# A fused MetaFormer layer: the router product in split float32r parts, and one normalisation product moved from GpSimd to VectorE

## What was changed

- Router: the product is made from z3_hi and z3_lo, per tile of 128 tokens: z3_hi is the stationary operand and a 16-column float32r tile `rout_parts` (hi and lo of the router weights) is moved; then z3_lo is stationary and the 8 hi columns are moved, into the first 8 of those columns. The logits come out with tokens on partitions. `z3_full` and its copy on ScalarE go; TensorE waits for z3_lo ahead of the router. VectorE adds the two halves with a tensor_reduce in place of the 32x32-block transpose.
- `centred` = (x_tok - mean) * g0: made on VectorE by four scalar_tensor_tensor at the end of the step, after the last `weigh`, in place of two 128x512 tensor_tensor on GpSimd.
- Turn of z3 comes after the first value tile, turn of z2 after the second (before: ahead of the first, and after the first).
- Top-2 arithmetic on VectorE: the indices are copied to float32 first, the probabilities take two small operations, the one-hot compare two.

```diff
@@ -47,7 +47,7 @@
 
 
 X, T0, T1, X1 = range(4)
-Z2_TURN = 0
+Z3_TURN, Z2_TURN = 0, 1
 
 SCALAR_TILE = 1
 
@@ -126,7 +126,7 @@
         less_over_c = sb("less_over_c", [P, P])
         minus_half = sb("minus_half", [P, 3, TILES])
         eps_rows = sb("eps_rows", [P, 4, TILES])
-        expert_ids = sb("expert_ids", [P, TILES * 2, E])
+        expert_ids = sb("expert_ids", [P, 2, E])
         g0_row = sb("g0_row", [P, C])
         b0_row = sb("b0_row", [P, C])
         cols = sb("cols", [P, 5])
@@ -137,6 +137,7 @@
         mix_lo = sb("mix_lo", [P, HID], F32R)
         exp_hi = sb("exp_hi", [P, E * C], F32R)
         exp_lo = sb("exp_lo", [P, E * C], F32R)
+        rout_parts = sb("rout_parts", [P, 2 * E], F32R)
 
         whiten = sb("whiten", [P, C])
         keyrecep = sb("keyrecep", [P, HID + C])
@@ -148,7 +149,7 @@
         scaled = sb("scaled", [P, HID + C])
         full = sb("full", [P, HID + C])
         full_exp = sb("full_exp", [P, E * C])
-        full_rout = sb("full_rout", [P, BLOCK])
+        full_rout = sb("full_rout", [P, E])
 
 
         x_in = sb("x_in", [P, SLOTS, TOKENS])
@@ -158,7 +159,6 @@
         neg_mean = sb("neg_mean", [P, 4, TILES])
         rstd = sb("rstd", [P, 4, TILES])
         shift = sb("shift", [P, 4, TILES])
-        less_mean = sb("less_mean", [P, TILES, C])
         centred = sb("centred", [P, TILES, C])
         t0 = sb("t0", [P, SLOTS, TILES, C])
         z1 = sb("z1", [P, TILES, C])
@@ -174,14 +174,14 @@
         gated_kv = sb("gated_kv", [P, TOKENS])
         x1 = sb("x1", [P, UNROLL, TILES, C])
         z3 = sb("z3", [P, TILES, C])
-        z3_full = sb("z3_full", [P, TOKENS])
         z3_hi = sb("z3_hi", [P, TOKENS], F32R)
         z3_lo = sb("z3_lo", [P, TOKENS], F32R)
-        logits = sb("logits", [P, TILES, BLOCK])
+        logits = sb("logits", [P, TILES, E])
         top_logit = sb("top_logit", [P, TILES, 8])
         top_index = sb("top_index", [P, TILES, 8], U32)
-        logit_gap = sb("logit_gap", [P, TILES, 2])
-        gap_tanh = sb("gap_tanh", [P, TILES, 2])
+        top_id = sb("top_id", [P, TILES, 2])
+        logit_gap = sb("logit_gap", [P, TILES])
+        gap_tanh = sb("gap_tanh", [P, TILES])
         top_prob = sb("top_prob", [P, TILES, 2])
         one_hot = sb("one_hot", [P, TILES, 2, E])
         gates = sb("gates", [P, TILES, E])
@@ -212,7 +212,7 @@
 
         x_tok_ready, z1_ready, silu_ready, z2_ready, z2_hi_ready = (
             sem(n) for n in ("x_tok_ready", "z1_ready", "silu_ready", "z2_ready", "z2_hi_ready"))
-        z2_full_ready, z3_full_ready = sem("z2_full_ready"), sem("z3_full_ready")
+        z2_full_ready = sem("z2_full_ready")
         relu_ready, squared_ready = sem("relu_ready"), sem("squared_ready")
         gate_ready, z3_ready, z3_hi_ready, gap_tanh_ready, y_ready = (
             sem(n) for n in ("gate_ready", "z3_ready", "z3_hi_ready", "gap_tanh_ready", "y_ready"))
@@ -225,14 +225,14 @@
             sem(n) for n in ("centred_ready", "t0_ready", "t1_ready", "z2_lo_ready"))
         gated_kv_ready, x1_ready, z3_lo_ready = (sem(n) for n in ("gated_kv_ready", "x1_ready", "z3_lo_ready"))
         logits_ready = sem("logits_ready")
-        top_logit_ready, top_index_ready, logit_gap_ready, top_prob_ready, one_hot_ready, one_hot_weighted, gates_ready = (
-            sem(n) for n in ("top_logit_ready", "top_index_ready", "logit_gap_ready", "top_prob_ready",
+        top_logit_ready, top_index_ready, logit_gap_ready, top_id_ready, top_prob_ready, one_hot_ready, one_hot_weighted, gates_ready = (
+            sem(n) for n in ("top_logit_ready", "top_index_ready", "logit_gap_ready", "top_id_ready", "top_prob_ready",
                              "one_hot_ready", "one_hot_weighted", "gates_ready"))
         weighted_ready = sem("weighted_ready")
 
         rstd_t_ready, shift_t_ready = sem("rstd_t_ready"), sem("shift_t_ready")
         rstd_x1_ready, shift_x1_ready = sem("rstd_x1_ready"), sem("shift_x1_ready")
-        carried_ready, less_mean_ready = sem("carried_ready"), sem("less_mean_ready")
+        carried_ready = sem("carried_ready")
         halves_added, quarters_added, experts_added = (
             sem(n) for n in ("halves_added", "quarters_added", "experts_added"))
         y_sum_ready = sem("y_sum_ready")
@@ -284,10 +284,6 @@
         def block_order(t):
 
             return t.rearrange("p (j t a) -> p t j a", j=QUADS, t=TILES)
-
-        def tokens_of(t, j):
-
-            return t[:].rearrange("c (t j r) -> c j t r", t=TILES, j=QUADS)[:, j]
 
         def lasts(place):
 
@@ -425,12 +421,6 @@
             def step(s, q):
                 k = q % SLOTS
 
-                g = s - 4
-                if live(g):
-                    wait_for(pe, z3_ready, g)
-                    wait_for(pe, silu_ready, s - 2)
-                    turn(turn_b, lambda t: z3[:, t, :], z3_turned)
-
                 g = s - 3
                 if live(g):
                     wait_for(pe, squared_ready, g, HB)
@@ -445,6 +435,12 @@
                         if t == TILES - 1:
                             last.then_inc(value_done, 1)
 
+                    g = s - 4
+                    if t == Z3_TURN and live(g):
+                        wait_for(pe, z3_ready, g)
+                        wait_for(pe, silu_ready, s - 2)
+                        turn(turn_b, lambda t: z3[:, t, :], z3_turned)
+
                     g = s - 2
                     if t == Z2_TURN and live(g):
                         wait_for(pe, z2_ready, g)
@@ -453,14 +449,16 @@
 
                 g = s - 4
                 if live(g):
-                    wait_for(pe, z3_full_ready, g)
+                    wait_for(pe, z3_lo_ready, g)
                     if live(s - 5):
                         wait_weighted(pe, s - 5, 3)
                     else:
                         wait_for(pe, relu_ready, s - 3, HB)
-                    for j in range(QUADS):
-                        last = pe.matmul(hidden[1][j * BLOCK:(j + 1) * BLOCK, 0:P], full_rout[:], tokens_of(z3_full, j),
-                                         start=True, stop=True, tile_position=(0, j * BLOCK))
+                    for t in range(TILES):
+
+                        tok, both_parts = slice(t * P, (t + 1) * P), hidden[1][:, t * 2 * E:(t + 1) * 2 * E]
+                        pe.matmul(both_parts, z3_hi[:, tok], rout_parts[:], start=True, stop=False)
+                        last = pe.matmul(both_parts[:, 0:E], z3_lo[:, tok], rout_parts[:, 0:E], start=False, stop=True)
                     last.then_inc(router_done, 1)
 
                 g = s - 1
@@ -520,7 +518,6 @@
 
                 g = s - 4
                 if live(g):
-                    wait_for(pe, z3_lo_ready, g)
                     for c in range(CHUNKS):
                         t, h = divmod(c, 2)
 
@@ -565,8 +562,6 @@
                     wait_for(act, z3_turned, g)
                     wait_for(act, experts_done, g - 1, CHUNKS)
                     act.activation(z3_hi[:], turn_b[:], ACT.Identity, bias=1.0).then_inc(z3_hi_ready, 1)
-                    wait_for(act, router_done, g - 1)
-                    act.activation(z3_full[:], turn_b[:], ACT.Identity, bias=1.0).then_inc(z3_full_ready, 1)
 
                 g = s - 2
                 if live(g):
@@ -681,15 +676,18 @@
                 for h, means in enumerate(expert_means):
                     part = slice(h * TOKENS, (h + 1) * TOKENS)
                     dve.tensor_tensor(full_exp[:, part], means[:], raw_exp[:, part], ALU.add)
-                dve.tensor_tensor(full_rout[:, 0:E], rout_means, raw_rout[:], ALU.add).then_inc(full_ready, 1)
+                dve.tensor_tensor(full_rout[:], rout_means, raw_rout[:], ALU.add).then_inc(full_ready, 1)
 
             def prepare_experts():
 
                 dve.wait_ge(full_ready, 2)
                 dve.wait_ge(weights_split, 1)
-                dve.tensor_copy(exp_hi[:], full_exp[:]).then_inc(weights_hi_ready, 1)
+                dve.tensor_copy(exp_hi[:], full_exp[:])
+                dve.tensor_copy(rout_parts[:, 0:E], full_rout[:]).then_inc(weights_hi_ready, 1)
                 dve.wait_ge(weights_hi_ready, 2)
-                dve.tensor_tensor(exp_lo[:], full_exp[:], exp_hi[:].bitcast(F32), ALU.subtract).then_inc(weights_split, 1)
+                dve.tensor_tensor(exp_lo[:], full_exp[:], exp_hi[:].bitcast(F32), ALU.subtract)
+                dve.tensor_tensor(rout_parts[:, E:], full_rout[:], rout_parts[:, 0:E].bitcast(F32), ALU.subtract
+                                  ).then_inc(weights_split, 1)
 
             def pair_statistics(src, row, pairs=range(TILES // 2)):
 
@@ -711,6 +709,13 @@
                 dve.wait_ge(x_loaded[k], load_count(g, k))
                 wait_for(dve, carried_ready, g - UNROLL, 16)
                 dve.transpose(x_tok[:, q].rearrange("p t (j r) -> p t j r", r=BLOCK), block_order(x_in[:, k, :])).then_inc(x_tok_ready, 1)
+
+            def make_centred(g, q):
+                dve.wait_ge(rstd_t_ready, count(g))
```

(42 more changed lines are left out.)

## The program it belongs to

```python
def _ln(x, g, b):                      # over the 128 channels
    mu = jnp.mean(x, axis=-1, keepdims=True)
    var = jnp.mean(jnp.square(x - mu), axis=-1, keepdims=True)
    return (x - mu) * jax.lax.rsqrt(var + EPS) * g + b

def _block(x, ...):                    # L0_conv; tokens are independent
    t = _ln(t, ln0_g, ln0_b)
    y1 = _ln(t, ln1_g, ln1_b)
    t = t + (sigmoid(y1) * y1) @ W_out.T
    y2 = _ln(t, ln2_g, ln2_b)
    wht = y2 @ W_whiten.T
    k = square(relu(wht @ W_key.T))
    return t + sigmoid(wht @ W_recep.T) * (k @ W_value.T)

def _L0_ffn_ref(x, router_w, router_b, expert_w, expert_b):   # 8 experts, top 2
    router_probs = softmax(x @ router_w + router_b)
    top_p, top_i = jax.lax.top_k(router_probs, 2)
    top_p = top_p / sum(top_p)
    expert_out = einsum('bnd,edc->bnec', x, expert_w) + expert_b
    return sum over the two of top_p * expert_out[top_i]

x = x + _block(_ln_c(x)) + (the same of the transposed image, transposed back)   # both halves are equal
t = tokens of x
t = t + _L0_ffn_ref(_ln_t(t))
```

## The kernel as it stood

| | |
|---|---|
| time, median of 3 runs (range) | 2071.82 us (2070.8 to 2075.59) |
| profiled execution: time / span | 2071.82 / 2070.0 us |
| busy: TensorE (matmul) / its weight loads | 2018.0 (97%) / 1757.6 us (85%) |
| busy: VectorE / ScalarE / GpSimd | 1759.3 (85%) / 1838.4 (89%) / 1408.7 us (68%) |
| granted TensorE clock, mean | 0.994 |
| `less_mean` and `centred` on GpSimd, one each per step | 1.041 and 1.288 us |
| `z3_full` on ScalarE, one per step | 0.632 us |
| GpSimd's longest wait (L899, for an accumulating DMA) | 448.6 us over 126 |
| transpose of the logits / one-hot compare on VectorE | 0.309 / 0.219 us |

### One profiled run, no edit

One profiled execution on the slowest core, in us unless ns is written; L12 is line 12 of the kernel. 1 busy time (PEld: TensorE's weight loads), 2 busy tenths in 40 slices (PEclk: granted clock), 3 DMA queues, 4 the chain that ended last, 5 costly groups with the idle time before them and its releaser, 6 DMA issues.

```text
span 2070.0 us, 48939 instructions
## 1 busy us (share of the span) xinstructions
PE 2018.0 (97%) x13404; PEld 1757.6 (85%) x13404; DVE 1759.3 (85%) x5650; ACT 1838.4 (89%) x4484; POOL 1408.7 (68%) x1810
## 2 busy tenths in 40 slices
PE   3999999999999999999999999999999999999998
PEld 2888888888888888888888888888888888888886
DVE  4788888888888888888888888888888888888875
ACT  3899999999999999999999999999999999999884
POOL 3467767767767767767767767767767767767652
PEclk8999999999999999999999999999999999999999
DMA  2389999999999999999999999999999999999887
GB/s 69 67 171 188 185 189 184 184 188 187 183 188 185 183 189 185 183 189 184 184 188 186 182 189 185 182 189 187 182 188 186 183 189 186 179 185 189 172 158 143
DMA packets 241032, 366.88 MB, mean 177 GB/s; under 512 B 27363, under 2 KB 159715, under 8 KB 224868
## 3 DMA queue, kind: packets, MB, share of 16 engines
q0 software_dynamic: 91008, 297.84, 77.1%
q1 hardware_dynamic: 149988, 68.63, 13.3%
HBM read 35.01 MB, written 33.55 MB: 33 GB/s over the span
## 4 chain that ended last, share of the span: by engine, by line
PE 86%; DMA 4%; POOL 4%; issue 2%; ACT 2%; DVE 1%; SPq 0%; POOLq 0%; ACTq 0%; DVEq 0%
PE psum L443 20%; PE psum L382 15%; PE psum L380 15%; PE psum L381 15%; PE psum L414 8%; PE psum L500 5%; PE psum L508 5%; DMA weighted<-weighted 4%; PE psum L462 2%; POOL rstd L919 1%; ACT z L556 1%; POOL weighted L878 1%; POOL centred L871 0%; POOL rstd L909 0%; POOL less_mean L868 0%
## 5 line engine op out<-in xcount | busy, mean ns | idle before, releaser
L443 PE MATMUL psum<-wvalue,squared 128*128 128x128 f32 x4096 | 501.0, 276 | 0.7 <-ACT squared L604 0.5
L443 PEld LDWEIGHTS psum<-wvalue,squared 128*128 128x128 f32 x4096 | 479.2, 192 | 1.2 <-ACT squared L604 0.7
L825 DVE TENSOR_TENSOR weighted<-psum,gates 128x1024 f32<-128x1024 f32 x384 | 452.1, 1204 | 13.1 <-PE psum L382 13.0
L878 POOL DMA_DIRECT2D weighted<-weighted x378 | 439.2, 1270 | 2.9 <-issue 2.8
L556 ACT ACTIVATE z<-t,shift,rstd 128x128 f32<-128x128 f32 x1024 | 424.6, 508 | 14.2 <-POOL shift L922 11.4
L380 PE MATMUL psum<-exp_hi,z_hi 128*128 128x512 f32 x1024 | 416.2, 406 | 3.7 <-ACT relu L599 2.0
L382 PE MATMUL psum<-exp_hi,z_lo 128*128 128x512 f32 x1024 | 405.4, 396 | 0.0
L381 PE MATMUL psum<-exp_lo,z_hi 128*128 128x512 f32 x1024 | 404.6, 395 | 0.0
L919 POOL TENSOR_TENSOR rstd<-var_eps,minus_half 128x12 f32<-128x12 f32 (+1 forms) x129 | 290.3, 2250 | 91.0 <-DVE var_eps L707 90.6
L899 POOL TENSOR_TENSOR paced<-minus_half 128x1 f32<-128x1 f32 x132 | 25.4, 194 | 448.6 <-DMA weighted<-weighted 448.6
L599 ACT ACTIVATE relu<-psum 128x512 f32<-128x512 f32 x512 | 304.5, 595 | 15.3 <-PE psum L382 2.9
(11 more groups left out here) (96 smaller groups left out, 3939.8 us busy)
## 6 DMA issues: line engine op xcount, KB each, us to landing
weighted<-weighted POOLq DMA_DIRECT2D x126, 1024.0 KB, 10.1
weighted<-weighted POOLq DMA_DIRECT2D x126, 512.0 KB, 5.7
x_in<-in_x SPq DMA_DIRECT2D x512, 64.0 KB, 2.0
t<-x_tok POOLq DMA_DIRECT2D x128, 256.0 KB, 6.0
out<-y_out SPq DMA_DIRECT2D x512, 64.0 KB, 2.8
weighted<-weighted POOLq DMA_DIRECT2D x126, 256.0 KB, 7.2
weighted<-x POOLq DMA_DIRECT2D x126, 256.0 KB, 3.8
raw_exp<-in_expert_w SPq DMA_DIRECT2D x1, 512.0 KB
```

The source lines that it names most:

```text
L443: last = pe.matmul(value[:, t * C:(t + 1) * C], squared[:, j, t * P:(t + 1) * P], wvalue[:, j, :], start=(j == 0), stop=(j == HB - 1))
L825: dve.tensor_tensor(weighted[:, q, :, t * C:(t + 1) * C], expert_pairs[t % PAIRS].rearrange("p (e c) -> p e c", e=E), gates[:, t, :].unsqu ...
L878: pool.dma_start(weighted[:, slot, 0:n].rearrange("p e t -> p (e t)"), weighted[:, slot, n:2 * n].rearrange("p e t -> p (e t)"), accum_op= ...
```

## Timing with the edit

The edit cost 2.2% of the run time.

| | before | after |
|---|---|---|
| time, median of 4 runs (range) | 2071.49 us (2070.8 to 2075.59) | 2118.89 us (2116.75 to 2119.61) |
| span of the profiled execution | 2070.0 us | 2117.3 us |

The change makes the kernel slower: the ratio is 1.0223, 95% interval 1.0205 to 1.0241, or +47.4 us.

What follows compares the result with a forecast made beforehand. The prediction took TensorE to bound the steady loop: 2072 us before, plus 36 us for the router's new form over 128 steps, minus 6 us in the fill, gave 2102 us, with a range of 2066 to 2145 us.

Steps and rivals of the forecast that it cites:

- TensorE alone bounds the loop: Steady loop, 400 to 1000 us: TensorE busy all 600 us, so work taken from ScalarE and GpSimd buys nothing.
- Both prices of that term: Router on TensorE: 0.36 us before, eight matmuls at 0.08 us (0.64 us) after; +36 us over 128 steps.
- the risk on the high side: Router: 0.11 us per matmul plus a short stall on z3_lo, giving a time above 2140 us.
- the sum: Whole kernel: 2072 us before, +36 for the router, -6 in the fill, giving 2102 us.
- VectorE just fits: Steady step: VectorE's added 1.1 and 0.25 us should fit its 1.9 us idle per step; no stall counted for z3_lo.
- The fill saves 6 us: Fill: the shorter path to centred saves about 1.2 us in each of some five steps, -6 us.
- The other side: Router costs the same, matmuls near 0.045 us; fill and drain save up to 12 us: 2060 us; chance of faster 0.14.

## Looking back

### Why the prediction was right, and which of its terms were off

The forecast was 2102 us, 30 more than before; measured were 2118.89 us, 47 more. The direction and the cause were right, and the sizes were not.

**TensorE alone bounds the loop, so that work taken from ScalarE and GpSimd buys nothing there: right.** TensorE was busy in all of the 600 us between 400 and 1000 us, before and after. GpSimd lost two operations of 2.33 us per step and ScalarE one of 0.63, and the steady step still grew from 15.546 to 15.985 us.

**The main cause is the form of the router product on TensorE.** Before, it was a float32 matmul in four 32-column blocks that ran side by side; now it is eight float32r matmuls, each with a full 128-column weight load for 16 or 8 moved columns. A spare copy of the old form, put into the kernel before, made its steady step 0.55 us longer; a spare copy of the new form in the same place made it 0.89 us longer. One for the other is 0.35 us of the 0.44 us by which the step grew, about four fifths. In total times the spares added 63.9 and 109.4 us; their difference of 45.5 us comes nearer to the measured 47.4 than the steps do, and that is partly luck.

**Both prices of that term were too low, and the errors partly cancelled.** The prediction took 0.08 us for each new matmul, halfway between the old router's 0.045 and the turns' 0.11 us. It is 0.11 us: 0.89 to 0.91 us per step and not 0.64. A turn's 0.11 us had looked as if its 128 moved columns might be most of it. They are not needed: in the spare copy of the new form, with 64 columns moved in place of 16 and 8 the pace stayed 0.11 us, with weights 64 columns wide it was 0.06 us. The width of the weight sets the price. For the old router the prediction took 0.36 us, the distance from its first matmul to the next instruction. The stretch ahead of it already holds 0.1 us more than its matmuls need. In the kernel before, 24 value records stand there:

```profile
1001.97 2.84 PE L443 MATMUL psum<-wvalue,squared 128*128 128x128 f32 x24
```

They take 2.77 us up to the router at 1004.74 us, and 2.68 us in the chain of waits. A spare copy between value tiles cost 0.55 us of a steady step. So the exchange cost 0.35 us per step where 0.28 was forecast. The same error of the old price is why the risk on the high side, 0.11 us per matmul and a time above 2140 us, had the right matmul and the wrong time.

**What the sum left out.** The other 0.09 us of the step's growth are not the router's form. About 0.03 us came with `centred` on VectorE: z3_lo, which the router now needs, ended 0.14 us ahead of the router's first matmul, against 1.3 us with `centred` on GpSimd. About 0.05 us are in the key and expert products, whose matmuls are the same as before; their cause stays open. The step grew by 0.44 us in all, and not by 0.28.

**VectorE just fits: right to within 0.03 us per step.** Its work grew from 527 to 564 us in 600, by 1.38 us per step (1.35 forecast), and it found room because the wait ahead of the x_tok transpose shrank from 114.0 to 6.4 us, as GpSimd issued the releasing DMA earlier. z3_lo came about as TensorE arrived; the profile shows one wait for it, of 1.5 us, in the whole run. With `centred` moved to VectorE in the kernel before, and nothing else, the time fell to 2066.49 us from 2073.34. With `centred` given back to GpSimd in the kernel after, it was 2120.32 us, no better than the whole change. Neither direction shows VectorE as a cause of the loss.

**The fill saves 6 us: not as told.** With `centred` alone moved, the value product near 400 us stood at 396.02 us, against 395.88 before, so the fill saved nothing there. The gain came at the other end: 5.9 us in the drain, the last steps, where the chain had run through GpSimd and its accumulating DMAs. In the whole change, 128 steps at 0.44 us would be 56 us and 47.4 were measured, 9 us less. Most of that is no gain of the shorter path. With the spare copies, and with `centred` given back to GpSimd, the total also stayed 5 to 6 us under 128 times the growth of the steady step (70 and 63.9, 114 and 109.4, 52 and 47.0 us): the first and last steps do not pay in full. That leaves 3 to 4 us for the move of `centred`, hardly more than the scatter of the runs. That the term of 6 us came out near that size is luck, as the saving it named, in the fill, was not there.

**The other side** was the router at about the price of the old one, 0.045 us per matmul. With weights 128 columns wide a matmul took 0.11 us, which rules it out for this form.

Left open: the new order of the turns and the new top-2 arithmetic were not run by themselves. The two moved turns took 0.44 us each before and after. What the two can do to the step is bounded by the 0.05 to 0.06 us that the router's form and `centred` leave over.

### What to carry to other kernels

When one engine is busy without a gap, first ask what the change does to its own instructions, however small their product is: a router with 8 outputs cost 0.9 us per step because it loaded eight full weights. Price small matmuls by the width of the stationary operand, and put the small side there if the layout allows, as the old router did. Where the array's tiling changes, read the price from the growth of a whole step with a spare copy put in, and not from the starts of the blocks alone. Compare steady steps as well as total times: two totals can agree where the steps do not. Here an engine at 94% that hardly appears in a wait of the bounding engine cost next to nothing, and relief for an engine off the path showed only at the end of the run.

### What the runs showed of the hardware

- With few moved columns, the width of the weight set the pace of these matmuls: 0.11 us for 128 columns, 0.06 us for 64, the same with 64 or with 16 and 8 moved columns.
- Four 32-column blocks in float32 between full-width matmuls took 0.36 us from their first start to the next instruction, but made a steady step 0.55 us longer. 0.1 us of the rest lies ahead of the first block, 0.09 us behind the last, and neither shows as idle time. Eight full-width small matmuls in the same place show as much behind them (1.07 us for the next eight value records), and a shorter stretch ahead (1.71 us and not 1.88).
- Weights 64 columns wide cost 0.50 us per copy for eight matmuls, of which the first took 0.11 us up to the next start and the others 0.06 us. The stretch ahead of them was 1.71 us, without the 0.1 us that the 32-column blocks show.
